# One operand of VectorE's large instructions in PSUM, squares of the x blocks on ScalarE, and closed forms for nodes with one constant end

**Profiler page.** The page is one execution under the profiler, slowest core; times in us unless marked ns, Lnnn a source line. Parts: engine busy times, 40 slices in busy tenths (PEclk is TensorE's granted clock), DMA queues, the critical chain, the costliest instruction groups (busy, mean ns, idle before and its releaser), DMA issues. The chain is left out here.

```text
span 3263.7 us, 17577 instructions
## 1 busy us (share of the span) xinstructions
PE 468.0 (14%) x3241; PEld 426.7 (13%) x3241; DVE 2466.0 (76%) x4732; ACT 155.2 (5%) x264; POOL 2399.8 (74%) x2225
## 2 busy tenths in 40 slices
PE   1100000000001011200000220100000002454555
PEld 1000000000000011200000220100000002454454
DVE  9887888897986579877788666898934613777878
ACT  0000000000000010001000000200100000111111
POOL 7777777777767688677656777878777777777770
PEclk9999999999999995655555655555555556767667
DMA  1123211112971331475433132002112014555553
GB/s 33 23 29 55 24 24 27 27 24 52 29 27 24 94 95 22 97 115 126 143 90 100 31 73 52 21 19 67 31 53 65 26 41 103 145 146 135 145 125 98
DMA packets 370989, 216.88 MB, mean 66 GB/s; under 512 B 257938, under 2 KB 329016, under 8 KB 370872
## 3 DMA queue, kind: packets, MB, share of 16 engines
q0 software_dynamic: 73968, 74.33, 12.6%
q1 hardware_dynamic: 206334, 76.90, 11.7%
q10 hardware_dynamic: 90570, 64.49, 8.0%
HBM read 130.49 MB, written 92.41 MB: 68 GB/s over the span
## 5 line engine op out<-in xcount | busy, mean ns | idle before, releaser
L957 POOL DMA_INDIRECT arena<-in_x_dram,arena x784 | 800.3, 1021 | 261.4 <-issue 255.2
L1152 POOL DMA_INDIRECT arena<-x_d,arena x392 | 409.7, 1045 | 126.3 <-issue 126.3
L981 POOL DMA_INDIRECT arena<-rec_d,e_idx x341 | 387.6, 1137 | 104.0 <-issue 104.0
L1022 POOL DMA_INDIRECT x_d<-arena x325 | 370.6, 1140 | 101.9 <-issue 101.9
L995 POOL DMA_INDIRECT arena<-hist_d,arena x199 | 232.1, 1166 | 107.3 <-issue 59.1
L1480 PE MATMUL ps_all<-arena 128*128 128x128 f32 x1176 | 231.5, 384 | 168.6 <-DVEq L2720 168.6
L1480 PEld LDWEIGHTS ps_all<-arena 128*128 128x128 f32 x1176 | 222.3, 294 | 179.8 <-issue 169.8
L1355 PE MATMUL ps_all<-ident,arena 128*128 128x128 f32 x236 | 63.7, 433 | 826.3 <-DVEq L1561 826.3
L1918 DVE TENSOR_TENSOR ps_all<-arena 128x640 f32<-128x640 f32 (+5 forms) x90 | 103.3, 1148 | 103.7 <-DMA arena<-hist_d,arena 99.3
L989 POOL DMA_INDIRECT arena<-rec_d,arena x100 | 120.6, 1206 | 46.8 <-issue 30.2
L1355 PEld LDWEIGHTS ps_all<-ident,arena 128*128 128x128 f32 x236 | 43.3, 219 | 845.8 <-DVEq L1561 845.8
(11 more groups left out here) (408 smaller groups left out, 2161.7 us busy)
## 6 DMA issues: line engine op xcount, KB each, us to landing
x_d<-arena ACTq DMA_DIRECT2D x48, 520.0 KB, 3.0
arena<-x_d SPq DMA_DIRECT2D x48, 520.0 KB, 3.8
arena<-in_x_dram,arena POOLq DMA_INDIRECT x784
rec_d<-arena ACTq DMA_DIRECT2D x14, 896.0 KB, 9.8
arena<-in_x_dram ACTq DMA_DIRECT2D x48, 256.0 KB, 3.0
out_dram<-arena ACTq DMA_DIRECT2D x48, 256.0 KB, 2.5
hist_d<-arena SPq DMA_DIRECT2D x9, 1120.0 KB, 9.8
arena<-m_d SPq DMA_DIRECT2D x196, 51.0 KB
```

Of the source, the lines that this page charges most:

```text
L957: nc.gpsimd.indirect_dma_start(hidden[h][:, c, a * C:(a + 1) * C], None, x, bass.IndirectOffsetOnAxis(ap=gx[:, a, g * GC + c:g * GC + c + ...
L981: nc.gpsimd.indirect_dma_start(rec[:, REC_AT[k] + c, :], None, rec_d, bass.IndirectOffsetOnAxis(ap=e_idx[:, at:at + 1], axis=0), bounds_ch ...
L1022: nc.gpsimd.indirect_dma_start(x1_d[0:N], bass.IndirectOffsetOnAxis(ap=rec[:, c, 66:67].bitcast(I32), axis=0), rec[:, c, 0:XW], None, boun ...
L1152: nc.gpsimd.indirect_dma_start(got[h][:, c, :], None, x1_d[0:N], bass.IndirectOffsetOnAxis(ap=src_g[:, at:at + 1], axis=0), bounds_check=N ...
```

**Starting point.**

| what | before |
|---|---|
| median of 3 runs | 3271.29 us |
| profiled execution: time, span | 3265.57 us, 3263.7 us |
| VectorE busy, GpSimd busy over the span | 2466.0 us, 2399.8 us |
| ScalarE busy, TensorE busy | 155.2 us, 468.0 us |
| GpSimd's 466 transfers and one iota, 1050 to 1800 us: busy | 537.9 us, of it 203 record gathers at 1194 ns, 100 level records at 1206 ns, 80 history gathers at 1090 ns, 71 tails at 1075 ns |
| GpSimd's waits, 1300 to 1800 us | 35.3 us for stored histories (3 times), 16.6 us for VectorE's order of the levels, 9.1 us for ScalarE |
| GpSimd's 139 record gathers, 1800 to 2660 us | 1052 ns each |
| GpSimd's waits for others, 1800 to 2660 us | 3.8 us, for ScalarE |
| VectorE's waits, 1000 to 2720 us | 99.3 us for gathered histories (3 times), 94.7 us for x blocks to load, 26.4 us for histories of BR to be stored (9 times) |
| ten iterations on BU, then its finish | 2080.8 to 2223.1 us, to 2252.6 us |
| last x block on VectorE done; first new row scattered | 1978.0 us; 2010.4 us |
| store of one iteration of BR, issue to landing | 9.8 us |

**Computes.**

```python
def _layernorm(x, axis=-1, eps=1e-05):
    m = jnp.mean(x, axis=axis, keepdims=True)
    v = jnp.var(x, axis=axis, keepdims=True)
    return (x - m) / jnp.sqrt(v + eps)
...
        sqrt_w = jnp.sqrt(weights)[:, None]

        def step(f, _):
            up = jnp.maximum(f[edge_dst] - f[edge_src], 0.0) * sqrt_w
            inf_norm = jax.ops.segment_max(up, edge_src, num_segments=n)
            inf_norm = jnp.maximum(inf_norm, 0.0)
            return (f + inf_norm, None)
        out, _ = jax.lax.scan(step, signal, None, length=itr)
...
        out_deg = jnp.maximum(jax.ops.segment_sum(ones, src, num_segments=N), 1.0)
        in_deg = jnp.maximum(jax.ops.segment_sum(ones, dst, num_segments=N), 1.0)
        feat_src = feat * (out_deg ** (-0.5))[:, None]
        msg = feat_src[src] + edgeFeat
        agg = jax.ops.segment_sum(msg, dst, num_segments=N)
        rst = agg @ weight
        rst = rst * (in_deg ** (-0.5))[:, None]
        return rst + bias
    x = _layernorm(x + _L0_gnn_ref(x, edge_weight, src, dst, 10), axis=-1)
    x = _layernorm(x + _L1_gnn_ref(x, edge_attr_32, L1_gnn_weight, L1_gnn_bias, src, dst), axis=-1)
```

**Modification.** VectorE's large instructions with two operands in SBUF take one of them from PSUM: the lane numbers for the one-hots (`ps_iota`), the bias (`bias_p`), the means, reciprocals and fading factors, the own rows of unread nodes (`ps_own`), the rises of the ends. For this PSUM is divided anew, looked-up columns come in batches of 24 in place of 32, and turned one-hots use 6 banks in place of 8. The x blocks aren't doubled any more (the variance's epsilon is quartered), and ScalarE squares them. Nodes of BR and BU with one end get a closed form: one product for each stored step in BR, none in BU; those with more ends iterate. An unread block of AU does its first iteration before it waits for its histories. A finish subtracts the mean twice, once into PSUM and once in place.

```diff
-        U_COLS = 5 * SIDE // C
-        u_first = ps_all[:, 0:5 * SIDE].rearrange("p (a b) -> p a b", b=C)
-        ps_rest = ps_all[:, 5 * SIDE:8 * SIDE]
+        U_COLS = 4 * SIDE // C
+        u_first = ps_all[:, 0:4 * SIDE].rearrange("p (a b) -> p a b", b=C)
+        ps_rest = ps_all[:, 4 * SIDE:4 * SIDE + NRE * P]
+        ps_own = ps_all[:, 4 * SIDE:6 * SIDE].rearrange("p (a b) -> p a b", b=C)
+        ps_ends = ps_all[:, 3 * SIDE:4 * SIDE].rearrange("p (a b) -> p a b", b=C)
+        ps_values = ps_all[:, 0:2 * OLD_COLS].rearrange("p (a c) -> p a c", a=2)
+        ps_iota = ps_all[:, 7 * SIDE - P:7 * SIDE]
+        ps_room = 7 * SIDE
+
+        def in_bank_7(n):
+            nonlocal ps_room
+            ps_room += n
+            assert ps_room <= 8 * SIDE
+            return ps_all[:, ps_room - n:ps_room]
+
+        stat = [in_bank_7(UN) for _ in range(3)]
...
+        bias_p = in_bank_7(C)
+        ps_key, ps_off = in_bank_7(OLD_NODES), in_bank_7(NLG)
+        for t in d1:
+            t["mean"], t["rstd"] = in_bank_7(DROWS), in_bank_7(DROWS)
...
+            def square(h, np_, n):
+                act.wait_ge(s_mid, n)
+                nc.scalar.activation(d1[h]["sq"][0:np_], d1[h]["y"][0:np_], ACT.Square).then_inc(s_squares, 1)
...
+                    for h in range(2):
+                        square(h, P, n * 2 + h + 1)
...
-            def iterate(k, lo, layers, ends_of, stored=0):
+            def iterate(own, layers, ends_of, target=None, rises=u_first, stored=0):
 
 
                 n0 = layers[0][1]
-                own = rows_of_class(k, lo, lo + n0)
-
-                def rise(n, at):
-                    return u_first[:, 0:n, :] if at == 0 else u_more[:, at - n0:at - n0 + n, :]
-
                 steps = [(col, n, at, own[:, 0:n, :]) for col, n, at in layers if n > 1]
                 single = layers[len(steps):]
                 if single:
                     col, _, at = single[0]
                     steps.append((col, len(single), at, own[:, 0:1, :].to_broadcast([P, len(single), C])))
                 for col, n, at, base in steps:
-                    done.inc(V.tensor_tensor(rise(n, at), ends_of(col, n, at), base, ALU.subtract))
+                    done.inc(V.tensor_tensor(rises[:, at:at + n, :], ends_of(col, n, at), base, ALU.subtract))
                 v.wait_ge(s_dve, done.value())
                 for col, n, at, base in steps:
-                    done.inc(V.scalar_tensor_tensor(rise(n, at), rise(n, at), 0.0, weights_of(col, n), ALU.max, ALU.mult))
+                    rise = rises[:, at:at + n, :]
+                    done.inc(V.scalar_tensor_tensor(rise if at else u_more[:, 0:n], rise, 0.0, weights_of(col, n),
+                                                    ALU.max, ALU.mult))
                 v.wait_ge(s_dve, done.value())
                 for col, n, at in layers[1:]:
-                    step(V.tensor_tensor(u_first[:, 0:n, :], u_first[:, 0:n, :], rise(n, at), ALU.max))
+                    step(V.tensor_tensor(u_more[:, 0:n, :], u_more[:, 0:n, :], rises[:, at:at + n, :], ALU.max))
                 if stored:
                     v.wait_ge(s_hist, stored)
-                step(V.tensor_tensor(own, own, u_first[:, 0:n0, :], ALU.add))
+                step(V.tensor_tensor(own if target is None else target, own, u_more[:, 0:n0, :], ALU.add))
+
+            def fading(c0, n):
+
+                w = rec_cols(c0, c0 + n, 64, 65)
+                once, later_ = [t[:, 0:n].unsqueeze(2) for t in fade[0:2]]
+                done.inc(V.tensor_scalar(once, w, -1.0, 1.0, ALU.mult, ALU.add))
+                step(V.tensor_scalar(later_, w, 1.0, None, ALU.is_gt))
+                step(V.tensor_tensor(later_, later_, w, ALU.mult))
+                step(V.tensor_tensor(later_, later_, once, ALU.add))
+
+            def faded(k, t):
+                return fade[k][:, t].unsqueeze(2).to_broadcast([P, t.stop - t.start, C])
...
+                    if not self.added:
+                        for c0, w, at, _ in self.parts:
+                            done.inc(V.tensor_tensor(y[:, at:at + w], self.own[:, at:at + w],
+                                                     rec_cols(c0, c0 + w, C, 2 * C), ALU.add))
+                        v.wait_ge(s_dve, done.value())
                     step(V.tensor_reduce(self.sum, y, AX.X, ALU.add))
                     step(V.tensor_scalar(self.sum, self.sum, 1.0 / C, None, ALU.mult))
-                    step(V.tensor_tensor(y, y, self.sum.unsqueeze(2).to_broadcast([P, n, C]), ALU.subtract))
                     for a in range(0, n, U_COLS):
                         b = min(n, a + U_COLS)
-                        step(V.tensor_tensor(u_first[:, 0:b - a, :], y[:, a:b], y[:, a:b], ALU.mult))
+                        mean = self.sum[:, a:b].unsqueeze(2).to_broadcast([P, b - a, C])
+                        step(V.tensor_tensor(u_first[:, 0:b - a, :], y[:, a:b], mean, ALU.subtract))
+                        step(V.tensor_tensor(y[:, a:b], y[:, a:b], mean, ALU.subtract))
+                        step(V.tensor_tensor(u_first[:, 0:b - a, :], y[:, a:b], u_first[:, 0:b - a, :], ALU.mult))
                         step(V.tensor_reduce(self.var[:, a:b], u_first[:, 0:b - a, :], AX.X, ALU.add))
...
+            def x_blocks(n, np_, hs):
                 def bc(a):
                     return a[0:np_].unsqueeze(2).to_broadcast([np_, DROWS, C])
 
-                def centre():
-                    step(V.tensor_reduce(u["sum"][0:np_], u["y"][0:np_], AX.X, ALU.add))
+                for h in hs:
+                    u = d1[h]
+                    y = u["y"][0:np_]
+                    v.wait_ge(s_in[h], n * 16 + 16)
+                    step(V.tensor_reduce(u["sum"][0:np_], y, AX.X, ALU.add))
                     step(V.tensor_scalar(u["mean"][0:np_], u["sum"][0:np_], 1.0 / C, None, ALU.mult))
-                    step(V.tensor_tensor(u["y"][0:np_], u["y"][0:np_], bc(u["mean"]), ALU.subtract))
-                    step(V.tensor_tensor(u["sq"][0:np_], u["y"][0:np_], u["y"][0:np_], ALU.mult))
-                    step(V.tensor_reduce(u["var"][0:np_], u["sq"][0:np_], AX.X, ALU.add))
+                    step(V.tensor_tensor(y, y, bc(u["mean"]), ALU.subtract))
+                    v.sem_inc(s_mid, 1)
+                for h in hs:
+                    v.wait_ge(s_squares, n * 2 + h + 1)
+                    step(V.tensor_reduce(d1[h]["var"][0:np_], d1[h]["sq"][0:np_], AX.X, ALU.add))
                     v.sem_inc(s_var, 1)
-
-                def norm():
-                    v.wait_ge(s_std, n)
+                for h in hs:
+                    u = d1[h]
+                    target = u["o"][0:np_]
+                    v.wait_ge(s_std, n * 2 + h + 1)
                     step(V.reciprocal(u["rstd"][0:np_], u["std"][0:np_]))
                     step(V.tensor_tensor(target[:, :, C:2 * C], u["y"][0:np_], bc(u["rstd"]), ALU.mult))
                     step(V.tensor_tensor(target[:, :, 0:C], target[:, :, C:2 * C],
-                                         bias_b[0:np_].unsqueeze(1).to_broadcast([np_, DROWS, C]), ALU.add))
+                                         bias_p[0:np_].unsqueeze(1).to_broadcast([np_, DROWS, C]), ALU.add))
                     v.sem_inc(s_res, 1)
-                return centre, norm
-
-            def x_blocks(n, np_, hs):
-                parts = []
-                for h in hs:
-                    u = d1[h]
-                    v.wait_ge(s_in[h], n * 16 + 16)
-                    step(V.tensor_scalar(u["y"][0:np_], u["y"][0:np_], 2.0, None, ALU.mult))
-                    parts.append(norm_steps(u, np_, u["o"][0:np_], n * 2 + (h + 1)))
-                    parts[-1][0]()
-                for _, norm in parts:
...
-                                             iota_p.unsqueeze(1).to_broadcast([P, hi - lo, P]), ALU.is_equal))
+                                             ps_iota.unsqueeze(1).to_broadcast([P, hi - lo, P]), ALU.is_equal))
...
-                        done.inc(V.tensor_tensor(u_more[:, a:a + c], ends, base, ALU.subtract))
+                        done.inc(V.tensor_tensor(ps_ends[:, a:a + c], ends, base, ALU.subtract))
...
+            def read_constant():
+                M, n = CAPS[BR][1], CAPS[BR][0]
+                c0, c1 = REC_AT[BR] + M, REC_AT[BR] + n
+                ends, x_of = rec_cols(c0, c1, 0, C), rec_cols(c0, c1, C, 2 * C)
+                left = u_first[:, 0:n - M]
+                begin(BR)
+                fading(c0, n - M)
+                step(V.tensor_tensor(left, ends, x_of, ALU.subtract))
+                step(V.tensor_scalar(left, left, 0.0, None, ALU.max))
+                step(V.tensor_tensor(ends, x_of, left, ALU.add))
+                first = f_read[:, NA:NA + M]
+                for it in range(ITERATIONS):
+                    step(V.tensor_tensor(left, left, faded(min(it, 1), slice(0, n - M)), ALU.mult))
```

(94 more changed lines are left out.)

45 lines of the change are left out of this document (14 added, 31 removed).

**Effect.** Run time went down by 3.8%.

| what | before | after |
|---|---|---|
| median time | 3270.98 us (4 runs, 3269.11 to 3273.7) | 3146.97 us (4 runs, 3144.28 to 3150.28) |
| profiled execution: time, span | 3265.57 us, 3263.7 us | 3150.28 us, 3148.2 us |
| GpSimd takes up the level records | 1359.4 us, after a wait of 16.6 us | 1336.7 us, after 28.3 us |
| GpSimd takes up the last level's histories | 1803.1 us | 1764.8 us |
| first new row scattered | 2010.4 us | 1959.9 us |

The ratio is 0.9621, with a 95% interval of 0.9604 to 0.9637: 124 us less. The profiled execution shows 115.5 us less; the runs of each kernel spread over some 5 us. The times within the span are read from the timeline.

A forecast was written before the change was run, and what follows sets the result against it. GpSimd, issuing indirect transfers one after another, was taken to bound the kernel from 1050 to 2660 us. 3271 - 68 (GpSimd's excess) - 54 (VectorE's gain) + 4 (extra work) = 3153 us, between 3105 and 3205.

The forecast's parts named there:

- GpSimd's excess after 1800 us: GpSimd's scatters and gathers after 1800 us: 79 us over 1.00 us a transfer, of which 68 us were counted as going.
- VectorE's gain before 1800 us: Before 1800 us GpSimd also waits 61 us for VectorE and level blocks; x-block pairs and one-hots' excess give 54 us.
- extra work: Extra subtractions, copies and smaller batches cost about 6 us, mostly off the path; 4 us were taken.
- the one-hots' excess: Before 1800 us: GpSimd's excess at the one-hots that waits no more, some 10 us of the 54.
- gives nothing: Loop on the read constants: it stays as slow as its stores of 9.8 us, so no gain.
- off the path: Constant unread nodes, ten iterations at 2100 to 2220 us: losing some 100 us of VectorE work does not count.
- VectorE itself no faster: VectorE's operands: the change acts on GpSimd through them and makes VectorE itself no faster.
- The way to a slower kernel: x blocks: ScalarE's squares queue behind store waits, adding 3 us to each of 24 pairs; then 3290 us; slower 0.03.

**Why the prediction was right, and which step was not.**

The prediction said 3153 us (3105 to 3205); 3147 us were measured.

**The main cause.** In the kernel before, GpSimd issued 1036 indirect transfers one after another between 1075 and 2646 us and for the most part set the time there. A transfer beside a VectorE instruction with two operands in SBUF was often held up, one beside an instruction with one of the two in PSUM was not: 3.50 us against 1.00 us for a record gather beside the same one-hots. With only the operands put back in SBUF the kernel took 3213.4 us, 66 us more than 3147.0, and a scatter 1117 ns in place of 990, while VectorE was as busy as in the changed kernel (2328.3 against 2329.0 us). That is over half of the 124 us when the rest of the change is there. Without VectorE's smaller work the operands gained less: with all nodes iterating and the doubling and squares back on VectorE, the kernel took 3216.3 us, 52 us less than the kernel before. The rest is VectorE's smaller work, which counts where GpSimd waits for VectorE: with the doubling and squares of the x blocks back on VectorE the kernel took 43 us more.

The Trainium skill, "SBUF — State Buffer", section "Who interferes with whom", says that a VectorE instruction with two SBUF inputs contends with a GpSimd instruction that reads SBUF, and that one with at most one SBUF input, outside the engine's 2-port modes, does not. The traces agree for these transfers: beside VectorE instructions with two SBUF tensors 184 of 537 were over 0.1 us late in the kernel before, and beside those with one of the two in PSUM none of 581 after the change.

**GpSimd's excess after 1800 us: right, sized low.** The prediction found 79 us in which transfers there lasted over 1.00 us, and counted 68 of them as going; 0.7 us were left. Not all of it is the operands: with them back in SBUF, 59 us of excess were there and not 79, as the closed form and the shorter pairs of x blocks had taken away pairs of SBUF operands too.

**VectorE's gain before 1800 us: right in kind, sized high.** 50 us were expected: 24 us for 11 pairs of x blocks, 20 us for nine more, 10 us for one-hots that GpSimd no longer suffers from, less 4 us of extra work. GpSimd came to the last level's histories 38.3 us earlier (1764.8 against 1803.1 us). The first eight pairs gave what was said, 2.3 us each against 2.2. The 10 us for the one-hots' excess did not come: 37 us of excess went away ahead of the level records, but VectorE had their order ready only 22.7 us earlier, and the wait for it grew from 16.6 to 28.3 us. With the operands back in SBUF that point came only 6 us later. From there to the last level's histories another 15.6 us came, where 20 were expected. The two sizes missed in opposite ways and nearly cancelled, which was luck: from the last level's histories to the last new row 81 us were gained (760.7 us in place of 841.6) where 68 were booked, and before them 38 where 50 were.

**The loop on the read nodes with constant ends "gives nothing": nearly.** An iteration was set by the store of 9.7 us and the writes of 2.6 us between stores, in which VectorE then waited 4.5 us. But the closed form's preparation, 8.6 us with its first product, stands ahead of the first store, and the loop ended after 130.0 us in place of 123.9. With this loop as in the kernel before, its last new row came 5.6 us earlier; the measured times (3142.6 and 3147.0 us) are too close to tell apart.

**The step that failed: the iterations of the unread nodes with constant ends are "off the path".** They were, in the schedule before: ready at 2252.5 us, wanted by GpSimd at 2289.9, a slack of 37 us. The prediction gave as its reason that VectorE waits 99.3 us for histories; it did not ask when GpSimd would want these rows, which by its own terms would be much earlier. It was 106 us earlier (2184.2 against 2289.9 us). With these nodes iterating again in three parts (operands in PSUM) the kernel took 3175.2 us, 28 us more, with a wait of 29.6 us in front of their rows. Some 10 us of that are the cutting in parts (156.2 us for the iterations in place of 146.0), so by estimate 19 us are what the old loop would have cost. The total did not suffer, because the change has the closed form, so the 68 us that were booked for the operands could be had. Without the closed forms and with the squares on VectorE the operands' move gave 52 us, with 35.9 us lost in that wait.

**"VectorE itself no faster": right.** The one-hot of 4608 elements in a lane took 4960 ns with both operands in SBUF and 4953 ns with one in PSUM.

**The way to a slower kernel did not open.** It was that ScalarE's squares come late and add 3 us to each of 24 pairs. ScalarE's square takes 0.64 us, and VectorE waited for one only once, 0.8 us, at the last rest of rows. The 3290 us that were named do not follow from the prediction's terms: 24 pairs at 3 us, less 29 us of slack, are 43 us more than 3153, that is 3196 us.

**What to carry to other kernels.**

Where GpSimd issues indirect transfers one after another and bounds a stage, look at the length of its transfers beside each kind of VectorE instruction, not at VectorE's busy time: here an operand moved to PSUM left VectorE's instruction as long as it was (4960 and 4953 ns), and the stage gained. After an engine is freed, take the slack of everything it waits for anew, with the new times: what was off the path by 37 us would have cost some 19 us by estimate (28 us as it was run, in three parts) once GpSimd came 106 us earlier. And before an iteration loop is made cheaper, see what ends it: this loop had a store of 9.7 us in every round and kept the store's pace, some 12.5 us for most rounds before and some 12.7 after.

**What the runs showed of the hardware that was not expected.**

Being beside a pair of SBUF operands does not hold every transfer up: of 537 such transfers in the kernel before 184 were over 0.1 us longer. Beside an instruction of 0.7 us a transfer lasted up to 1.52 us, beside the one-hots of 7424 elements in a lane (7.89 us) one lasted 8.24 us. Which part of a transfer is held was not tried.

Instructions with one SBUF tensor may differ by their pace. Beside a multiplication by a constant over 3360 elements in 3.65 us four transfers lasted 0.98 us each, and beside a reduction over 3360 in 3.65 us 0.99 and 1.00 us. Beside the x blocks' doublings, which did 512 elements in 0.44 us, 25 of 31 transfers lasted 0.99 to 1.01 us and five 1.14 to 1.23 us. So the doublings may have held GpSimd up a little as well; no run here changes their pace alone. Beside a scan over two SBUF operands (3.42 us) one transfer lasted 3.09 us in the kernel before and 3.86 us after, where that scan was left as it was.
